# Attention steps issued in pairs, with part of the projection evictions on VectorE

## The edit

Two steps are put in the list at a time: scores of s and s+1, then the `av` matmuls of s-2 and s-1, then their `su` matmuls (that of a block's first step is held over to the next round), then the projection pieces of two steps. Before, the order for each step was scores of s, projection pieces, `av` and `su` of s-3. The bank `pj` is emptied by VectorE instead of ScalarE for pairs 3 to 7 (40 of 56 evictions).

```diff
-                    t2 = act.do(lambda e: e.activation(dst, B, AF.Copy), t, qk_free[c % 3])
+                    if c < 3:
+                        t2 = act.do(lambda e: e.activation(dst, B, AF.Copy), t, qk_free[c % 3])
+                    else:
+                        t2 = dve.do(lambda e: e.tensor_copy(dst, B), t, qk_free[c % 3])
...
-        LAG = 3
+        LAG = 2
...
-        def attend(s):
+        def attend(qs):
+
+            todo_ = [(0, q) for q in qs]
+            sums = late[:] + list(qs)
+            late.clear()
+            if sums and steps[sums[-1]][2] == 0:
+                late.append(sums.pop())
+            todo_ += [(1, q) for q in sums]
...
-            if sp_:
-                finish_block(c, j, n, t_av[s])
+                if what == 1 and last:
+                    finish_block(c, j, n, t_av[q])
...
-        for s in range(nstep + LAG):
+        for s in range(0, nstep + LAG, 2):
...
-                t_lastsc = scores(s)
-                nfill += 2.7 if c == 0 else 1.78
+                scores(s)
+                t_lastsc = scores(s + 1)
+            attend([q for q in (s - 2, s - 1) if 0 <= q < nstep])
+            if s < nstep:
+
+                nfill += 5.4 if c == 0 else 3.56
                 while fill and nfill >= 1:
-                    if s == skip:
-
-                        break
                     nfill -= 1
                     fill.pop(0)()
                     if len(fill) % 8 == 0:
-                        skip = s + 1
                         break
...
-            if s >= LAG:
-                attend(s - LAG)
-            tick()
-            if c >= NP - 2:
-                last_pair(s)
-            bgdone += bgrate
-            while seq and bgdone >= 1:
-                bgdone -= 1
-                bg_item()
+            for i in range(2):
+                tick()
+                if c >= NP - 2:
+                    last_pair(s + i)
+                bgdone += bgrate
+                while seq and bgdone >= 1:
+                    bgdone -= 1
+                    bg_item()
```

More of the change, by code:

```diff
@@ L656, in scores @@
             return t
-        def attend(s):
[L659 to L663, removed]
+        def attend(qs):
[5 more added lines that the diff above has]
+            todo_ += [(1, q) for q in sums]
             for what, q in todo_:
+                c, j, kc = steps[q]
+                n = 4 * c + j
+                last = kc == 4 * j + 2
                 ps = parts_of(q)
@@ L669, in attend @@
                         w = (V[:, k, (2 * c + hh) * 64:(2 * c + hh + 1) * 64], onesb)[what]
-                        end = sp_ and q == s and k == ps[-1][0]
+                        end = last and k == ps[-1][0]
                         fn = lambda e, hh=hh, w=w, dst=dst, q=q, k=k, lo=lo, at_=at_, end=end: e.matmul(
@@ L674, in attend @@
                         if what == 0 and hh == 0:
-                            toks = [t_E[s], t_V[(k, c // 4)], t_onb]
+                            toks = [t_E[q], t_V[(k, c // 4)], t_onb]
                             if k == 0:
@@ L683, in attend @@
                             pe.quiet(fn, *toks)
-            if sp_:
-                finish_block(c, j, n, t_av[s])
+                if what == 1 and last:
+                    finish_block(c, j, n, t_av[q])
+        late = []
         def finish_block(c, j, n, t):
@@ L1054, in last_pair @@
                 later(n + 5, lambda: norm1(1, "early"))
-        skip = -1
-        for s in range(nstep + LAG):
+        for s in range(0, nstep + LAG, 2):
             if s < nstep:
```

## The computation

```python
qkv = x @ w_qkv                                  # x: 2048 x 1024 for each core
q, k = rope(q), rope(k)                          # 16 heads of 64
scores = einsum('bhqd,bhkd->bhqk', q, k) * dh ** -0.5
attn = softmax(where(causal, scores, min))
x = layernorm(x + (attn @ v) @ w_out)
gate = silu(act_quant(x) @ weight_quant(w_gate).T)
up = act_quant(x) @ weight_quant(w_up).T
x = layernorm(x + act_quant(gate * up) @ weight_quant(w_down).T)
```

## The kernel as it stood

| | before |
|---|---|
| the profiled execution's own time | 1206.47 us |
| its span, slowest core (all: 1201.3 to 1204.9 us) | 1204.9 us |
| attention, first score matmul to last | 125.9 to 483.7 us |
| PE / ACT / DVE / POOL busy, 300 to 400 us | 94.17 / 92.55 / 73.38 / 31.45 us |
| eviction of `pj` on ACT (L411), 250 to 450 us, mean of 29 | 593 ns |
| GpSimd mask, two pieces (L653) / one piece (L649), mean, 250 to 450 us | 614 / 831 ns |
| DVE weight passes: absolute sum (L497) / quantizing (L521, L523), 250 to 450 us | 2276 / 1325, 1305 ns |
| DVE rotary passes (L431, L432, L433), 250 to 450 us | 1255, 1272, 1235 ns |
| granted TensorE clock, 150 to 600 us | 1.00 |

### Its profile

The page is one execution under the profiler, slowest core; times in us unless marked ns, Lnnn a source line. Parts: engine busy times, 40 slices in busy tenths (PEclk is TensorE's granted clock), DMA queues, the critical chain, the costliest instruction groups (busy, mean ns, idle before and its releaser), DMA issues.

```text
span 1204.9 us, 17116 instructions; the slowest of 8 cores (1201.3 to 1204.9 us)
## 1 busy us (share of the span) xinstructions
PE 1143.7 (95%) x6448; PEld 489.3 (41%) x6470; DVE 703.1 (58%) x999; ACT 656.2 (54%) x815; POOL 115.3 (10%) x185
## 2 busy tenths in 40 slices
PE   3998999999999988999999999999999999999998
PEld 1443333333333322444444444444444444444443
DVE  2359777677678634588874545545544544543343
ACT  3337699998999998354454344344344344342400
POOL 3011134122331230000000000000000000000000
PEclk9999899999999999999999999999999999999999
DMA  9999899976999784567784443443443433332482
GB/s 277 314 323 330 263 310 315 308 243 199 294 320 342 252 291 149 186 168 216 228 206 117 96 115 104 96 122 97 97 122 96 97 96 97 74 102 70 107 161 75
DMA packets 152705, 225.22 MB, mean 187 GB/s; under 512 B 107888, under 2 KB 112112, under 8 KB 137264
## 3 DMA queue, kind: packets, MB, share of 16 engines
q1 hardware_dynamic: 148784, 214.28, 60.7%
q0 software_dynamic: 3840, 9.84, 2.9%
HBM read 148.19 MB, written 46.53 MB: 162 GB/s over the span
## 4 chain that ended last, share of the span: by engine, by line
PE 75%; ACT 10%; DMA 8%; DVE 2%; POOL 2%; issue 1%; POOLq 0%; SPq 0%; DVEq 0%; ACTq 0%
PE sc L868 37%; PE av L932 16%; ACT E L644 7%; PE pj L401 6%; PE pj L787 5%; PE sc L631 4%; DMA ring<-wg 4%; PE av L671 3%; PE su L671 3%; PE sc L932 2%; DMA ring<-xu 2%; POOL swp L74 1%; DMA ring<-wu 1%; ACT Rb L693 1%; DMA swp<-QK 1%; DVE part L497 1%
## 5 line engine op out<-in xcount | busy, mean ns | idle before, releaser
L644 ACT ACTIVATE E<-sc,cst 128x1024 bf16<-128x1024 f32 (+1 forms) x288 | 292.2, 1069 | 32.5 <-PE sc L631 31.6
L878 ACT ACTIVATE sg<-sc,st 128x512 bf16<-128x512 f32 x128 | 87.7, 685 | 305.9 <-PE sc L868 280.5
L868 PE MATMUL sc<-TU,xqT 128*128 128x512 fp8e4 x1024 | 242.0, 379 | 0.0
L868 PE MATMUL sc<-TG,xqT 128*128 128x512 fp8e4 x1024 | 242.0, 379 | 0.0
L932 PE MATMUL av<-TD,hqT 128*128 128x512 fp8e4 x896 | 195.7, 379 | 0.0
L884 DVE TENSOR_TENSOR h<-sc,sg 128x512 f32<-128x512 f32 x128 | 88.2, 689 | 160.2 <-PE sc L868 137.9
L401 PE MATMUL pj<-xT,wqk 128*64 128x512 bf16 (+1 forms) x928 | 142.3, 395 | 19.8 <-DVE xT L354 18.8
L868 PEld LDWEIGHTS sc<-TG,xqT 128*128 128x128 bf16 x1024 | 100.2, 98 | 120.8
L868 PEld LDWEIGHTS sc<-TU,xqT 128*128 128x128 bf16 x1024 | 100.2, 98 | 120.9
L932 PEld LDWEIGHTS av<-TD,hqT 128*128 128x128 bf16 x896 | 87.6, 98 | 105.8
L631 PE MATMUL sc<-QK,QK 64*128 64x512 bf16 (+3 forms) x640 | 110.0, 355 | 21.1 <-ACT E L644 15.0
(11 more groups left out here) (88 smaller groups left out, 921.3 us busy)
## 6 DMA issues: line engine op xcount, KB each, us to landing
ring<-wg SPq DMA_DIRECT2D x28, 1024.0 KB, 19.3
ring<-wu SPq DMA_DIRECT2D x28, 1024.0 KB, 11.4
ring<-wd SPq DMA_DIRECT2D x16, 1024.0 KB, 11.0
dstg<-wd SPq DMA_DIRECT2D x16, 1024.0 KB, 7.0
hqs<-hq SPq DMA_DIRECT2D x64, 256.0 KB, 3.2
ring<-wqk SPq DMA_DIRECT2D x8, 1024.0 KB, 12.6
ring<-xu SPq DMA_DIRECT2D x8, 1024.0 KB, 25.1
swp<-QK POOLq DMA_DIRECT2D x64, 128.0 KB, 8.7
```

The lines of the kernel that those rows point to most:

```text
L644: t2 = act.do(lambda e: e.activation(Et[:, :, a:z], out[:, :, a:z], AF.Exp, bias=c_(4), scale=0.125), t, *more)
L868: fn = lambda e, kc=kc, dst=dst, W=W: e.matmul(dst, x_[:, kc, :], W[:, n, kc * 512:(kc + 1) * 512], start=(kc == 0), stop=(kc == 7))
L878: a = act.do(lambda e: e.activation(sg[b], G[b], AF.Silu, scale=col(t, 19)), tm, t_hs[t], sg_free[b])
```

## Measured

Slower: a run takes 1.6% more time than it did.

The changed kernel takes 1228.2 us (median of four runs, 1225.09 to 1228.36) against 1207.36 us (1206.89 to 1208.29) for the kernel before, run beside it: 20.8 us more, a ratio of 1.0164 (95% interval 1.0148 to 1.0179). It is slower, as forecast, inside the range of 1190 to 1230 us, but by more than two and a half times the 8 us of the sum. Some executions of the later comparisons ran in a slower state of the chip, with a lower granted clock on a whole die; all medians and ratios here leave them out.

What follows compares the result with a forecast made beforehand. TensorE was taken to set the pace in attention, with ScalarE nearly as full (94 and 93 of 100 us). The terms -27 + 28 + 3 + 10 + 4 - 10 gave +8 us, so 1215 us, range 1190 to 1230 us.

Steps and rivals of the forecast that it cites:

- VectorE empties `pj` late at times: 4 us: Projection bank evictions moved to VectorE: 73% busy with passes of 1.3 to 2.3 us, it was to cost 4 us.
- the saved shape switches: TensorE in attention: pairing halves the 0.19 us lost per step switching row and column tiles, saving 144 x 0.19 = 27 us.
- the lost slack: Paired scores need the second exponential of the round before, so the 1.0 us absorbing ScalarE's extra work is gone.
- 28 + 3 us of longer waits for the exponential: Block-ending logarithm and exponential stall TensorE about 1 us more per block, 28 us; ScalarE evictions of pairs 1 and 2, 3 us.
- 10 us for the mask: The second step's mask ends after TensorE wants it, about 0.2 us at 48 steps: 10 us.
- 10 us were taken back: Costs reduced by 10 us, since ScalarE's relief and narrower diagonal steps hide part of them.
- 28 blocks: Number of attention blocks at whose ends about 1 us more TensorE stall was counted, 28 us in all.
- the slack of 1.0 us: Before the change, scores come 2.5 us after those of s-2, whose exponential takes about 1.5 us, leaving 1.0 us.
- Relief of ScalarE: Moving 40 evictions takes 40 x 0.5 = 20 us off ScalarE; it was to help hide part of the costs.

## Review

### Why the prediction was right in direction and wrong in size

**The main cause.** Forecast were 1215 us, measured 1228.2 us. The kernel is slower because five evictions of the projection bank, one for each of pairs 3 to 7, stand in VectorE's list behind three rotary passes (3.7 us) and a background weight pass (2.3 to 2.5 us). There is one such bank, so TensorE stands for 2.3 to 3.0 us each time, 13.5 us in all with two short waits, and most of these stops are followed by 3.4 to 6.8 us at half clock. With these five evictions back on ScalarE and the other 35 left on VectorE the kernel took 1207.96 us, and with all 40 on VectorE but the weight pass listed after the eviction 1210.32 us, against 1206.28 us for the kernel before and 1228.2 us for the changed one. The Trainium skill, PSUM — Partial Sum Buffer, section "Engine vs sequencer instructions", calls the queues of ScalarE and VectorE "strict FIFO"; the trace agrees: the cast that empties the bank at 358.60 us starts as the weight pass ends, 4.2 us after the bank was full.

**The step that failed: "VectorE empties `pj` late at times: 4 us".** The cause was seen and mis-sized. Measured, the eviction costs 20 to 22 us: 1228.2 us (1.0164 times the kernel before) with it, 1205.95 us (0.9999 times) with all evictions on ScalarE. In the kernel that issues one step at a time, moving the same 40 evictions alone cost 12 to 13 us. I took the price from VectorE's busy share of 73% and the length of single passes. But the order in the list is fixed, so the worst order recurs at the same bank of every pair, and the run ahead of it is made of durations that the trace of before already had. At 356 us it lasts 6.1 us (352.5 to 358.6); 1.9 us of that ran before the bank was full, for 2.0 us TensorE had other work, and the cast itself adds 0.7 us: 2.9 us, where 2.98 us were measured.

**The clock was left out of the sum.** Between the paired kernels with and without VectorE's evictions, core 0 differs by 25.1 us of span: 12.0 us of idle time (93.9 against 81.9), about the 13.5 us of waits, and 13.1 us of busy time (1132.9 against 1119.8) for the same matmuls. But 7.5 us of this busy time (158.9 against 151.4) lie in the first 193.5 us, before any stop for the bank, where this execution was granted 0.94 against 0.99. Behind that point 5.6 us are left, and on core 4, by the same comparison, about 12 us. So the stretches at 1.2 GHz that follow the stops come with some 6 to 12 us of longer matmuls on top of the 13.5 us of waits, 40 to 90% of the stops' own length. With single steps the whole loss, 12 to 13 us, was no more than the 12.8 us of waits, with 3.6 us less waiting for the exponential beside them. The Trainium skill, TensorE: Matmul & The Clock Gate, section "What's actually happening", says that the gate goes by how busy the engine has recently been; the trace agrees so far as the half-clock stretch begins 1.2 us after the stop of 3.0 us at 356.4 us. That the clock alone causes the busy time was not isolated by a run.

**Right: the saved shape switches.** Forecast were 27 us less work on TensorE. With the pairing alone it is busy 23.9 us less on core 0, of which 20.6 us lie in attention (336.3 us from the first score matmul to the last, against 356.9). The Trainium skill, TensorEngine Tiling (Array Packing), section "Key Properties", says that changing the tiling mode drains the engine; the 0.1 us at each change in the trace (0.31 to 0.32 us from one pair to the next across a change, 0.22 us without one) agrees.

**Right in kind, too large in size: the lost slack.** Forecast were 28 + 3 us of longer waits for the exponential and 10 us for the mask, of which 10 us were taken back. Measured with the pairing alone on core 0: the waits for the exponential rose from 15.0 to 32.2 us, those for the mask from 6.2 to 12.0 us, and idle time in all by 20.7 us. In a kernel with the product one step later, moving the second score pair behind the products brought the waits for the exponential from 30.1 to 16.4 us, which shows where they come from. Block ends are the place, as forecast: with the pairing alone 24.4 of the 32.2 us end within 4 us of the start of a block's logarithm, against 12.9 of the 15.0 us in the kernel before. For 32 blocks that is 0.36 us more at each, not 1 us; a single wait is mostly 0.2 to 0.7 us. The sum also took 28 blocks where the kernel has 32, without saying why. The forecast net of the pairing was +4 us (-27 + 28 + 3 + 10 - 10); measured, it is nothing (1205.95 against 1206.6 us, ratio 0.9999). The step was counted at 1.25 us, but the 288 steps span 385.7 us (98.0 to 483.7), 1.34 us each; of the terms only the slack of 1.0 us was worked out with it.

**Relief of ScalarE was worth little.** The sum had no term of its own for it, only a share in the 10 us taken back. Taking 35 evictions of 0.6 us off ScalarE, without the five bad ones, brought the waits for the exponential from 32.2 to 27.7 us; the waits for the mask (12.0 to 15.3 us), for the block normalization on VectorE (none to 2.5 us) and for its rotary result (4.3 to 5.3 us) grew by as much. That kernel is 1.0025 times the one before (0.9997 to 1.0053), with all evictions on ScalarE it is 0.9999.

### What to carry to other kernels

Before moving an eviction onto another engine, don't price it by that engine's busy share: write out the longest run of instructions that can stand ahead of it in that engine's list between the end of its producer and the next use of the bank, and look for a run that recurs. A background pass of 2 us placed after a bank's eviction instead of before it was worth 17 us here. And count a stop of TensorE of 2 to 3 us at more than its length, since low clock may follow it: here 13.5 us of waits came with 6 to 12 us of longer matmuls.

### What the runs showed of the hardware

On core 0 of the changed kernel the clock dropped after single stops of 2.3 to 3.0 us in an engine that was busy 81 to 95% of the time around them, and each such stretch at 0.50 lasted 3.4 or 6.8 us. It didn't follow every stop: none came after the one at 306 us. The many short waits of the paired kernel without VectorE's evictions, 32.2 us over 69 waits of at most 1.7 us, left core 0 at 1.00 from 150 to 400 us and 0.97 from 400 to 500 us.

A lower clock also came without a stop. From 62.4 to 77.6 us core 0 of the changed kernel was granted 0.81, with TensorE busy 15.11 of these 15.2 us and 8.25 of the 8.3 us ahead of them. What brings it was not tested, but it makes the mean clock of a whole execution (0.981 on this core) a poor measure of what the stops cost.
